# A timetable for the end of attention, ten shared expert tiles ahead of the routed ones, and the finish summed on TensorE

### What is the reference?

```python
x = x + xattn(layernorm(x), ctx, ctx, mask, wq, bq, wk, bk, wv, bv, wo, bo)     # 64 x 128 x 128, ctx 64 x 120 x 128
# ffn on xf = layernorm(x), 8192 tokens, H = 128, I = 512, E = 8, K = 2
scores = sigmoid(xf @ gate_w + bias)
top_scores, top_idx = top_k(scores, K)
top_scores = top_scores / (sum(top_scores, -1) + 1e-06)
w = zeros((T, E)).at[arange(T)[:, None], top_idx].add(top_scores)
eo = gelu(einsum('th,ehi->tei', xf, up_w) + up_b) @ down_w + down_b             # per expert
combined = einsum('teh,te->th', eo * 0.1, w)
shared = (gelu(xf @ sw_up + sb_up) @ sw_down + sb_down) * 0.1
out = (shared + combined)
out = out / (max(abs(out), axis=-1) + 1e-06)
x = x + out
```

### Which lines change?

- The planned times of the last seven batches (57 to 63), three groups (13 to 15) and four portions (5 to 8) come from tables; the steps of the portions before them are also written anew, with nearly the same values.
- Ten shared tiles stand ahead of the routed ones, six behind. The planned times of the ten are a table too: the first begins before the last batch's attention is done, the last five come after the planned last scatter.
- The padding behind each expert's list is written once, of 512 rows, when the last portion's counts are known. Before, 1024 rows were written after the portion before the last, and the last portion's scatter waited for them.
- A shared tile's result is kept in `x2t` as it leaves the down multiply, without a transpose. In the finish TensorE sums both routed halves (by the identity) and the transposed shared part in one bank; VectorE reads the bank for the maximum and for one scale-and-add for each sequence. GpSimd has no part in the finish any more, and all `gl` are made on VectorE.
- `x` for the finish has 11 buffers, filled while the routed tiles run.

```diff
+LATE_BATCH = {
+    57: (-16.83, -7.53, -4.6, -3.83, -2.73, -2.52, -2.32, 2.79, 8.04),
+    58: (-10.24, -1.78, 0.46, 4.3, 7.82, 10.11, 13.21, 14.34, 16.18),
+    59: (-2.26, 3.15, 4.93, 8.07, 8.25, 14.25, 15.72, 16.67, 19.28),
+    60: (1.43, 10.41, 10.69, 12.13, 12.69, 17.37, 18.36, 22.11, 19.38),
+    61: (7.66, 10.95, 15.63, 15.6, 21.26, 22.48, 23.98, 30.21, 36.18),
+    62: (10.78, 15.29, 19.13, 22.21, 26.55, 31.7, 32.56, 34.13, 39.44),
+    63: (14.1, 20.59, 19.27, 24.24, 28.37, 34.5, 37.82, 40.54, 40.91),
+}
+LATE_GROUP = {
+    13: (-17.85, -10.54, -12.18, -7.19, -6.23, -5.73, -4.24, 2.93),
+    14: (-5.04, 19.35, 17.48, 19.93, 23.85, 26.99, 28.06, 34.02),
+    15: (32.18, 43.32, 35.13, 52.99, 53.86, 64.96, 67.49, 72.66),
+}
+LATE_PORTION = {
+    5: (-36.54, -31.36, -18.01, -2.04, 2.02, -14.87, 17.45, 0.05),
+    6: (1.74, 11.85, 14.77, 15.45, 17.87, 17.19, 68.75, 2.02),
+    7: (36.13, 37.26, 39.87, 49.56, 59.48, 71.47, 115.28, 15.43),
+    8: (81.84, 89.69, 121.75, 164.14, 183.7, 233.74, 234.49, 0.05),
+}
+TILE_FROM = (14.7, 40.06, 45.42, 68.76, 94.58, 231.86, 246.49, 347.29, 351.04, 363.66, 377.84)
...
-EARLY = 6
+EARLY = len(TILE_FROM) - 1
 TILES = ([("shared", n) for n in range(EARLY)] + [("routed", r) for r in range(NT)]
          + [("shared", n) for n in range(EARLY, NG)])
 R0 = EARLY
 LATE0 = EARLY + NT
-FIN0 = LATE0 + 3
-NX, NP, RG, NWT, NXT, NWS, NYO, NF = 5, 8, 5, 4, 3, 4, 3, 5
+FINS = [ti for ti, (kind, _) in enumerate(TILES) if kind == "shared"]
+FIN_FROM, FIN_STEP, FIN_STEP_LAST = 20.0, 3.6, 2.6
+NX, NP, RG, NWT, NXT, NWS, NYO, NF, NFX = 5, 8, 5, 4, 3, 4, 3, 5, 11
 C_ID, C_TRIL, C_PRIO, C_MJ, C_SEL, C_EPS = 0, 128, 256, 264, 268, 272
...
+            if t in LATE_BATCH:
+                times = LATE_BATCH[t]
+                us(end + times[0], "B", n, b)
+                us(end + times[0] + .01, "exp", n, 2 * b)
+                us(end + times[0] + .02, "exp", n, 2 * b + 1)
+                for time, stage in zip(times[1:], ("PV", "us", "tz", "norm", "tO", "oTs", "wo", "x1")):
+                    us(end + time, stage, n, b)
+                continue
+            at(t + 4 + .50, "B", n, b)
...
-        s = 4 * z + 10
-        if z <= 12:
-            steps = (.12, .68, 1.68, 3.68, 4.65, 4.68)
-            first, each = s + 4.7, .6
-        elif z == 14:
-            steps = (.02, .35, .68, 1.35, 1.10, 1.13)
-            first, each = s + 1.6, .3
-        elif z == 15:
-            steps = (-.6, -.20, -.18, -.17, -.10, 0.0)
-            first, each = 64 + (end + 2.2 - 448) / TAIL_SLOT, .1
-            at(s + .05, "pads", 0)
-        else:
-            s = 64 + (end - 448) / TAIL_SLOT
-            steps = [t / TAIL_SLOT for t in (8.2, 8.3, 10.5, 12.4, 12.5, 12.7)]
-            first, each = s + 13.0 / TAIL_SLOT, .02
-            at(s + 13.1 / TAIL_SLOT, "tiles", 0)
-        for (stage, i), after in zip((("er", 0), ("route", 0), ("route", 1), ("route", 2), ("rank", 0), ("place", 0)), steps):
-            at(s + after, stage, p, i)
+        s = 7.0 * (4 * z + 10) - end
+        times = LATE_PORTION.get(p, (s + .8, s + 4.8, s + 11.8, s + 32.6, s + 32.8, s + 25.8, s + 32.9, 4.2))
+        for (stage, i), time in zip((("er", 0), ("route", 0), ("route", 1), ("rank", 0), ("place", 0), ("route", 2)), times):
+            us(end + time, stage, p, i)
         for b in range(4 * (z - a)):
-            at(first + b * each + (.4 if z == 14 and b > 1 else 0), "scatter", p, b)
-    t0, step = end - 0.5, 1.6
+            us(end + times[6] + b * times[7], "scatter", p, b)
+    us(end + LATE_PORTION[NPOR - 1][4] + .1, "pads", 0)
+    us(end + LATE_PORTION[NPOR - 1][4] + .1, "tiles", 0)
+    def quarter(x):
+        if x < 4 * EARLY:
+            ti = max(int(x // 4), 0)
+            return end + TILE_FROM[ti] + (x / 4 - ti) * (TILE_FROM[ti + 1] - TILE_FROM[ti])
+        return end + TILE_FROM[EARLY] + 1.6 * (x - 4 * EARLY)
     for ti, (kind, n) in enumerate(TILES):
         def on(k, stage, i=0, ti=ti):
-            plan.append((t0 + step * (4 * ti + k), len(plan), stage, ti, i))
+            us(quarter(4 * ti + k), stage, ti, i)
         if kind == "routed":
...
             on(c + 4.1, "down", c)
         on(7.6, "ye")
-        on(8.7, "yT")
         if kind == "routed":
+            on(8.7, "yT")
             on(8.8, "yo")
             on(8.9, "send")
-        elif ti < FIN0:
-            on(8.8, "yo")
-    waiting = [n for kind, n in TILES[:FIN0] if kind == "shared"]
-    late, f, done = list(range(FIN0, len(TILES))), 0, []
-    while waiting or late:
-        time = t0 + step * 4 * LATE0 + 27.0 + 4.0 * f
-        if late and (not waiting or t0 + step * (4 * late[0] + 8.8) <= time):
-            key = ("finT", late.pop(0))
-        elif waiting:
-            key = ("finE", waiting.pop(0))
-        if key[0] == "finT":
-            time = max(time, t0 + step * (4 * key[1] + 8.8))
+    done, last = [], quarter(4 * len(TILES))
+    for f, ti in enumerate(FINS):
+        time = done[-1] + (FIN_STEP if done[-1] < last else FIN_STEP_LAST) if f else quarter(4 * LATE0) + FIN_FROM
+        time = max(time, quarter(4 * ti + 9.0))
         done.append(time)
-        load = done[f - NF + 1] + .45 if f >= NF - 1 else t0 + step * (4 * LATE0 + 9) + .01 * f
+        load = done[f - NF] + .2 if f >= NF else quarter(4 * LATE0 + 9) + .01 * f
+        plan.append((done[f - NFX] + .55 if f >= NFX else quarter(4 * LATE0) - 90 + 7 * f, len(plan), "f_x", f, 0))
         plan.append((load, len(plan), "f_load", f, 0))
-        plan.append((time - 1.5, len(plan), "fsum", f, 0))
-        plan.append((time, len(plan), *key, 0))
+        plan.append((time - .4, len(plan), "sum", f, 0))
+        plan.append((time, len(plan), "fin", f, 0))
         plan.append((time + .5, len(plan), "out", f, 0))
-        f += 1
     return [(s, n, i) for _, _, s, n, i in sorted(plan)]
...
                     e.wait_ge(v_set, 1)
                     for ex in range(NE):
-                        row = e.value_load(tab[0:1, 2 * NT + ex:2 * NT + ex + 1], min_val=0, max_val=XROWS - 2 * T)
-                        behind = xs_dram[bass.ds(row, 2 * T)].rearrange("(h p c) w -> h p c w", h=2, c=4)
-                        for h in range(2):
-                            e.dma_start(behind[h], padc[:, :, :]).then_inc(d_pad, 16)
+                        row = e.value_load(tab[0:1, 2 * NT + ex:2 * NT + ex + 1], min_val=0, max_val=XROWS - T)
+                        e.dma_start(xs_dram[bass.ds(row, T)].rearrange("(p c) w -> p c w", c=4), padc[:, :, :]).then_inc(d_pad, 16)
...
+                elif stage == "f_x":
+                    ff, g = n, fin_group(n)
+                    if ff == 0:
+                        e.wait_ge(m_B, 4 * NB)
+                        e.wait_ge(m_PV, NB)
+                        for r in range(NX):
+                            e.wait_ge(d_x1[r], 16 * ((NG - 1 - r) // NX + 1))
+                    if ff >= NFX:
+                        e.wait_ge(d_out[ff % NFX], 16 * (ff // NFX))
+                    e.dma_start(fx_[ff % NFX][:, :, :], x1_dram[T * g:T * g + T].rearrange("(b q) d -> q b d", b=GB)).then_inc(d_fx[ff % NFX], 16)
                 elif stage == "f_load":
                     ff, g = n, fin_group(n)
                     if ff == 0:
                         for q in range(NYO):
                             e.wait_ge(d_y[q], 64 * ((NT - 1 - q) // NYO + 1))
-                        for r in range(NX):
-                            e.wait_ge(d_x1[r], 16 * ((NG - 1 - r) // NX + 1))
                     if ff >= NF:
-                        e.wait_ge(d_out[ff % NF], 16 * (ff // NF))
-                        e.wait_ge(v_fin, 5 * (ff - NF + 1))
+                        e.wait_ge(m_fs, ff - NF + 1)
...
-                    if n == NPOR - 2:
+                    if n == NPOR - 1:
...
+                        e.tensor_scalar(x2t[:, r, :], bk[:, :], shb[:, 4:5], 0.1, ALU.add, ALU.mult).then_inc(v_ye, 1)
...
-                elif stage in ("finT", "finE"):
-                    ff = fin_of[stage, n]
-                    fa, fx = fa_[ff % NF], fx_[ff % NF]
-                    e.wait_ge(p_fs, ff + 1)
-                    e.wait_ge(d_f[ff % NF], 48 * (ff // NF + 1))
-                    if stage == "finT":
-                        e.wait_ge(m_yT, n + 1)
-                        own = banks[bank_of["yT", n, 0][0][0]][:, :].rearrange("p (c h) -> p c h", c=4)
-                    else:
-                        own = x2t[:, fin_group(ff), :].rearrange("p (c h) -> p c h", c=4)
-                    e.tensor_tensor(fa[:, :, :], own, fa[:, :, :], ALU.add).then_inc(v_fa, 1)
-                    e.wait_ge(v_fa, ff + 1)
-                    e.wait_ge(v_fin, 5 * ff)
-                    e.tensor_reduce(am[:, :], fa[:, :, :], AX.X, ALU.max, apply_absolute_value=True).then_inc(v_fin, 1)
-                    e.wait_ge(v_fin, 5 * ff + 1)
-                    e.wait_ge(p_tiny, 1)
-                    e.tensor_tensor(am[:, :], am[:, :], tiny[:, :], ALU.add).then_inc(v_fin, 1)
```

(107 more changed lines are left out.)

59 lines of the change are left out of this document (20 added, 39 removed).

### What does the profiler show before the change?

One profiled execution on the slowest core, in us unless ns is written; L12 is line 12 of the kernel. 1 busy time (PEld: TensorE's weight loads), 2 busy tenths in 40 slices (PEclk: granted clock), 3 DMA queues, 4 the chain that ended last, 5 costly groups with the idle time before them and its releaser, 6 DMA issues.

```text
span 936.5 us, 21625 instructions
## 1 busy us (share of the span) xinstructions
PE 805.4 (86%) x6909; PEld 548.4 (59%) x6909; DVE 665.1 (71%) x1733; ACT 652.5 (70%) x1182; POOL 596.8 (64%) x676
## 2 busy tenths in 40 slices
PE   0689999989989899999884799999999999996641
PEld 0245555555545455554543678888787888885430
DVE  4456668768667777856544677877777787778878
ACT  1367887877867678775655688888787888985420
POOL 6155665787877758686677512666565666667771
PEclk9899999989989899998957799999999999997775
DMA  5243223444322123121113464677676777265454
GB/s 168 71 131 104 83 85 114 142 132 131 121 80 73 57 64 93 41 77 42 32 43 134 160 230 145 233 265 249 236 254 228 262 237 258 86 175 147 134 146 134
DMA packets 102533, 131.12 MB, mean 140 GB/s; under 512 B 21271, under 2 KB 81495, under 8 KB 96407
## 3 DMA queue, kind: packets, MB, share of 16 engines
q1 hardware_dynamic: 93335, 110.33, 36.8%
q0 software_dynamic: 9088, 19.42, 6.0%
HBM read 78.79 MB, written 42.85 MB: 130 GB/s over the span
## 4 chain that ended last, share of the span: by engine, by line
PE 49%; POOL 20%; issue 16%; DVE 8%; ACT 6%; DMA 1%; SPq 0%; ACTq 0%; DVEq 0%; POOLq 0%
PE bank L1248 7%; POOL y_scratch L1114 6%; PE bank L1234 5%; ACT prob L682 4%; POOL xs_scratch L1107 4%; POOL gl L1124 3%; PE bank L1342 3%; PE bank L1343 3%; PE bank L1344 3%; PE bank L1328 3%; PE bank L1330 3%; PE bank L1265 3%; PE bank L1329 3%; PE bank L1253 3%; POOL prob L1090 3%
## 5 line engine op out<-in xcount | busy, mean ns | idle before, releaser
L682 ACT ACTIVATE prob<-bank,padb,sc 120x512 f32<-120x512 f32 x256 | 178.3, 777 | 91.3 <-PE bank L1253 91.3
L1114 POOL DMA_INDIRECT y_scratch<-yo,ti x156 | 157.4, 1009 | 126.0 <-DVE yo L1015 90.1
L1090 POOL TENSOR_SCALAR_AFFINE_SELECT prob<-prob 120x512 f32<-120x512 f32 x256 | 158.5, 635 | 86.6 <-ACT prob L682 82.7
L791 DVE TENSOR_REDUCE nm<-bank 128x4 f32<-128x480 f32 x256 | 150.3, 649 | 80.8 <-PE bank L1234 80.5
L994 DVE TENSOR_TENSOR gl<-gf,gh 128x512 fp32r<-128x512 f32 x192 | 131.6, 687 | 46.3 <-ACT gh L731 46.1
L1107 POOL DMA_INDIRECT xs_scratch<-x2r,idx x128 | 127.1, 993 | 41.0 <-issue 33.7
L731 ACT ACTIVATE gh<-gf 128x512 fp32r<-128x512 f32 x220 | 138.5, 630 | 5.2
L1248 PE MATMUL bank<-qblk,kT 32*120 32x512 f32 x512 | 115.5, 670 | 3.5 <-DVE nm L791 3.4
L726 ACT ACTIVATE gf<-bank,wt 128x512 f32<-128x512 f32 x156 | 106.0, 679 | 2.8 <-DVE gl L994 2.5
L1265 PE MATMUL bank<-prob,vm 120*32 120x128 f32 x2048 | 76.1, 294 | 7.3 <-POOL prob L1090 7.3
L726 ACT ACTIVATE gf<-bank,shb 128x512 f32<-128x512 f32 x64 | 43.9, 686 | 49.6 <-PE bank L1330 32.2
(11 more groups left out here) (191 smaller groups left out, 1741.2 us busy)
## 6 DMA issues: line engine op xcount, KB each, us to landing
wt<-w_scratch SPq DMA_DIRECT2D x39, 1032.0 KB, 5.1
xt<-xs_scratch SPq DMA_DIRECT2D x39, 280.0 KB, 4.7
w_scratch<-x2t SPq DMA_DIRECT2D x8, 1024.0 KB, 5.2
xs_scratch<-padc SPq DMA_DIRECT2D x23, 280.0 KB, 3.0
x<-in_x SPq DMA_DIRECT2D x16, 256.0 KB, 3.0
qblk<-qT SPq DMA_DIRECT2D x64, 64.0 KB, 2.4
x_scratch<-x SPq DMA_DIRECT2D x16, 256.0 KB, 3.7
fa<-y_scratch SPq DMA_DIRECT2D x16, 256.0 KB, 3.0
```

The source lines that it names most:

```text
L682: e.activation(prob[u % NP][0:LK, :], banks[bi][0:LK, :], ACT.Exp, scale=sc[0:LK, 0:1], bias=padb[0:LK, t:t + 1]).then_inc(a_ex, 1)
L791: e.tensor_reduce(nm[:, g, i // 2, :], bk[:, 0:480].rearrange("p (j k) -> p j k", j=4), AX.X, ALU.max, negate=True).then_inc(v_mx, 1)
L1090: e.affine_select(out=pv, in_=pv, compare_op=ALU.is_ge, fill=0.0, base=0, pattern=[[0, 4], [1, 128]], channel_multiplier=-1).then_inc(p_cu ...
L1114: e.indirect_dma_start(y_dram, bass.IndirectOffsetOnAxis(ap=ti_[r % NWS][:, c:c + 1], axis=0), yo_[r % NYO][:, c, :], None).then_inc(d_y[r ...
```

### How long did it take before?

| | before |
|---|---|
| median of 3 runs | 939.4 us (939.19 to 939.79) |
| the profiled execution | 938.19 us, span 936.5 us |
| TensorE busy | 805.4 us (86%) |
| VectorE busy | 665.1 us (71%) |
| ScalarE busy | 652.5 us (70%) |
| GpSimd busy | 596.8 us (64%) |
| mean granted TensorE clock | 0.924 |
| first and last routed tile taken up (`xl` from a bank) | 556.2 us, 803.6 us |

### Faster or slower?

The edit saved 3.8% of the run time.

The changed kernel takes 903.0 us (median of 10 runs, 900.05 to 908.16) against 939.6 us for the kernel before (10 runs, 934.26 to 942.49). The ratio is 0.9616, with a 95% interval from 0.959 to 0.9643: 36.6 us less. The forecast was 900 us, with a range from 882 to 919 us.

The account below looks back on a forecast made before the run. Bound by TensorE in the middle, mutual waits between attention and routed tiles, and GpSimd at the end. From 939 us, 36 less 3 gives 33 us saved, some 6 us more from VectorE: 900 us, 8 in 10 between 882 and 919.

Parts of the forecast that it names:

- The end of the kernel: After about 813 us: six tiles and sixteen finishes take about 87 us instead of 123 us, 36 us less.
- the relief of VectorE: At the end: GpSimd no longer slows VectorE beside it, some 6 us more saved.
- GpSimd bounds the end: At the end GpSimd sets the pace: 1.61 us a low-part subtraction, 1.36 us a sum, sums waiting 9.2 us for loads.
- Four more tiles ahead: Before the routed tiles: 23 us added, about 16 us falling into idle and slow clock, 4 us saved on transposes; net 3 us more.
- The strongest way to the other side: Tiles among the last batches delay the last scatter, half clock costs 30 us and 16 x 3; about 945 us; slower: 0.05.
- Halved padding: Halved padding writes are off TensorE's path, so nothing was counted for them.

### Why was the prediction right, and which of its steps were not?

**The main cause.** The 36.6 us (939.6 to 903.0 us) come from the end of the kernel: from the last routed tile taken up to the end it takes 94.3 us instead of 132.9 us, while the routed tiles start and end where they did (556.8 and 803.3 us against 556.2 and 803.6 us). Two things make the end short, and a third makes the second of them free. The new finish takes the sums off GpSimd and VectorE and no longer waits for stores, so that TensorE paces the end, busy for 20.0 of 20 us at a granted clock of 1.00; four shared tiles have left it; and the timetable lets these four run on TensorE while GpSimd still scatters rows. None of the three can be left out: each costs at least 20.8 of the 36.6 us when it is. With the timetable and ten tiles but the old finish the kernel takes 929.3 us; with the timetable and the new finish but six tiles ahead 928.8 us; with ten tiles and the new finish in the old order 923.8 us. How much of the finish's part is TensorE's sums, and how much the larger number of buffers for `x`, no run shows.

**The end of the kernel, forecast as 36 us shorter plus 6 us for the relief of VectorE: right.** The prediction summed six tiles and sixteen finishes paced by TensorE and came to 87 us after about 813 us; it was 84.6 us. Two sizes inside were off. A sum on TensorE was put at 3.2 us, from the time of eight weight-and-multiply instructions of another line; it takes 2.61 us (0.86 + 0.86 + 0.89). And only five of the sums were put on TensorE's time, the others on VectorE's at 2.9 us, 48 us together; in fact all sixteen are on TensorE's, 42 us, with VectorE waiting for it 15.2 us in all. What was counted apart as relief of VectorE, 6 us, is no term of its own, since the new end is not VectorE's; the total shrank by 38.6 us, between 36 and the 42 with it. That the sum still came out close is in part luck: the finishes put too high by 6 us made up for the 6 us of relief counted on top.

The Trainium skill, "FP8 and Floating Point Precision", section TensorE Precision Notes, says that true float32 takes four passes through the array. In this trace 512 float32 columns take 0.86 us, and fp32r multiplies of 512 columns follow one another by 0.233 us, 3.7 times less. That is near four if the fp32r multiply is one pass, which no run here shows.

**"GpSimd bounds the end", the reading of its 1.61 us low parts and of the chain of waits: only half right.** With all low parts moved to VectorE and nothing else changed, the kernel took 936.7 us instead of 938.6 us, 1.9 us less. VectorE, then busy 18.2 to 19.4 us of 20, held the end instead. The share of GpSimd in the chain (the low parts were 29% of it from 840 us on) was no measure of what their removal brings, because a second engine stood close behind. The new finish as a whole, with the sums on TensorE too, gives 12.4 us with six tiles ahead in the old order (938.6 us for the kernel before on the same chip, 926.2 us with it) and 26.3 us with the timetable and ten (929.3 to 903.0 us). Finish and tiles raise each other's worth. With the new finish, four tiles fewer at the end shorten it by 25.5 us (old order) and 27.3 us (timetable): 22.4 us for the tiles, 3.1 us that TensorE otherwise waits for the last tile's result, and in the second case 1.8 us for a slower last sum. With the old finish they shorten it by only 13.4 us, because the finishes go on at their own pace: with ten tiles, the timetable and the old finish the kernel ran for 47 us after TensorE had nothing left, at first with VectorE busy 19.1 of 20 us, then with the loads of each group waiting for the store of an earlier one (4.1 to 4.3 us each). The forecast saw that the sums wait 9.2 us for loads in the kernel before, and gave it no term.

The Trainium skill, "GPSIMD Engine Reference", section 3.1 Elementwise — side-by-side cycle accounting, gives 4497 ns for an addition of two float32 tensors with 2048 elements on GpSimd and 2293 ns on VectorE. Here, with 512 elements, the low part took 1.61 us on GpSimd in the mean, mostly with VectorE at work beside it, and 0.69 us on VectorE, 2.3 times less; with VectorE idle an addition of this shape took 1.26 us on GpSimd (run with the old finish on the changed order), 1.8 times VectorE's 0.69 us. That GpSimd is the slower one, by about this factor, agrees.

**"Four more tiles ahead cost 23 us, 16 of it falls into idle time, 3 us more in the end": right in sum (the routed start moved by 0.6 us), wrong in the step.** The prediction let the tiles fill idle time as a matter of course and gave the timetable no part in it. By themselves they do not: with ten tiles ahead in the old order the routed tiles started at 576.5 us (old finish) and 577.5 us (new finish) instead of 556.2 us, and with the old finish the kernel was slower than before, 949.9 us. In the old order the shared tiles stand behind the attention in every engine's order, and between 500 and 520 us TensorE is busy for only 10 to 12 us. Interleaved by the timetable they run from 475 us on, and the routed start is set by GpSimd's last scatter at 545.4 us and the reading of its rows. That the tiles themselves are then free was shown by taking four away: the start did not move forward (561.2 us, with the last scatter at 549.5 us) and TensorE waited 20 us, at a granted clock of 0.52.

**The strongest way to the other side, 945 us: did not happen.** It rested on tiles among the last batches that delay the last scatter, and on half the clock for 60 us of work and for the sums. The last scatter went out 2.6 us later than before (545.4 against 542.8 us), and the granted clock rose, while TensorE's idle time fell. From 455 to 500 and from 500 to 560 us, before and then after:

```profile
455.00:500.00 45.00, 35.89 (x337) 20.58 (x337) 17.64 (x68) 26.08 (x54) 36.49 (x47) 0.70 0.12 40
500.00:560.00 60.00, 44.58 (x186) 35.45 (x186) 41.06 (x125) 40.39 (x67) 28.97 (x28) 0.80 0.54 187
```

```profile
455.00:500.00 45.00, 37.09 (x390) 24.60 (x382) 29.83 (x102) 40.36 (x77) 30.30 (x39) 0.96 0.11 34
500.00:560.00 60.00, 50.02 (x219) 38.75 (x218) 42.93 (x113) 47.62 (x81) 36.24 (x35) 0.97 0.39 140
```

TensorE is busy for only 6.6 us more in these 105 us, yet some 22 us of multiplies (four tiles) have been added: the column before the DMA share, the granted clock, went from 0.70 and 0.80 to 0.96 and 0.97, and so the old work got shorter. Ahead of the routed tiles, idle time and clock came back together. A danger of the other kind did show: without the timetable the four tiles bring only 2.4 us with the new finish (926.2 to 923.8 us), because they put the routed start back by 23.2 us, and cost 11.3 us with the old one (938.6 to 949.9 us).

**Halved padding, counted as nothing:** not run by itself. The run with the new finish alone has it, and there the last scatter goes out at 542.2 us against 542.8 us before; nothing in it points to a gain, and nothing rules out a small one.

### What carries over to other kernels?

When a stage ends with two engines nearly full, work moved from the first to the second gives almost nothing (1.9 us here); count the next engine's load before you believe the chain, and look for a third engine that can take the work of both (12.4 to 26.3 us here, with more buffers). Ask also what the loads of a stage wait for: a load that waits for a store of 4 us can pace a stage whose engines need 3 us. Work put ahead of a waiting point is free only if its place in each engine's order comes before the wait: the same four tiles cost 20 us of routed start when placed behind the attention and nothing when interleaved. And measure parts together as well as alone: each of the three parts, taken off the whole, costs 20.8 to 26.3 us, more than half of the entire gain.

### What did the runs show of the hardware?

- VectorE's operations on two SBUF tensors and GpSimd's additions and subtractions hold each other up, and the one that begins second takes longer. In the end of the kernel before, VectorE's 128 x 512 operations of this kind took 0.69 us wherever GpSimd was not adding or subtracting. Begun 0.3 us after a GpSimd addition of 1.26 us, VectorE's product took 1.50 us (at 870.96 us); begun 0.02 us before a low part on GpSimd, VectorE's sum kept its 0.69 us and the low part took 1.81 us (at 878.8 us), against 1.29 us beside an idle VectorE. VectorE's longest such operation took 1.78 us; product and sum took 1.10 us in the mean. Operations of VectorE with only one input in SBUF did not grow there: the maximum, and the sum of a bank and an SBUF tensor, stayed at 0.69 us in the mean.
- TensorE's granted clock followed its gaps. With six tiles ahead and the timetable it was 0.52 in the 15.6 us from 540.0 us on in which TensorE did nothing. In the changed kernel, with gaps of at most 2.1 us from 500 to 520 us and at most 2.7 us from 520 to 540 us, it was 1.00 and 0.91.
- A float32 sum of three 128 x 512 tensors by the identity cost TensorE 2.61 us in a bank, one after the other without a gap, while VectorE took 2.2 us (0.69 + 0.17 + 0.18 + 1.13) to finish the group before; this pair is close to balance.
- GpSimd's indirect scatters of 128 rows followed one another by 1.26 us in the median case; 46 of them, from 484.3 to 545.4 us in the changed kernel, set the start of the next stage.
